# Products of the identity on TensorE ahead of the first transposes of a Mamba and mixture-of-experts block

## The edit

TensorE multiplies the identity by itself 64 times after the wait for the identity and gate_w, waits for the variance, and multiplies it 12 times more. The results go to the bank `po`, are read by nobody, and are overwritten by the first input projection. Nothing else is changed.

```diff
         @block.tensor
         def _(pe):
             pe.wait_ge(s_const0, 32)
+
+            def keep_running(n):
+
+                for _ in range(n):
+                    pe.matmul(po[:, 0:P], ident[:, :], ident[:, :], start=True, stop=True)
+
+            keep_running(64)
+            pe.wait_ge(s_var, 1)
+            keep_running(12)
 
             def turn_xn(c):
                 pe.wait_ge(s_xn, (c + 1) * NT)
```

## The program it belongs to

```python
xn = _layernorm(x, axis=-1)
# Mamba branch: d_in = 512, 16 states, 4 conv taps
x_, res = jnp.split(xn @ W_in, [d_in], axis=-1)
u = silu(causal_depthwise_conv(x_, conv_w) + conv_b)
delta, Bm, Cm = jnp.split(u @ W_x, [64, 80], axis=-1)
delta = softplus(delta @ W_dt + b_dt)
y = selective_scan(u, delta, -exp(A_log), Bm, Cm, D)
mamba = (y * silu(res)) @ W_out
# experts: the best 3 of 15 for each token, and one shared expert
scores = softmax(xn @ gate_w.T)
w, idx = top_k(scores, 3)
moe = sum_k w_k / sum(w) * geglu_expert[idx_k](xn) + shared_expert(xn)
out = x + mamba + moe
```

## Baseline

| what | value |
|---|---|
| profiled execution | 1357.19 us, span 1355.2 us |
| busy share of the span | DVE 94%, PE 85%, ACT 73%, POOL 71% |
| identity and gate_w, issue to landing | 0.76 us + 1.9 us, 1.21 us + 2.0 us |
| variance ready (L1281) | 21.13 us + 0.19 us |
| first TensorE instruction | 24.08 us |
| first scan drive on VectorE (L1179) | 98.56 us |

### Its profile

The page is one execution under the profiler, slowest core; times in us unless marked ns, Lnnn a source line. Parts: engine busy times, 40 slices in busy tenths (PEclk is TensorE's granted clock), DMA queues, the critical chain, the costliest instruction groups (busy, mean ns, idle before and its releaser), DMA issues. The chain is left out here.

```text
span 1355.2 us, 19799 instructions
## 1 busy us (share of the span) xinstructions
PE 1150.4 (85%) x5740; PEld 870.6 (64%) x5740; DVE 1279.4 (94%) x1665; ACT 984.0 (73%) x1810; POOL 967.3 (71%) x511
## 2 busy tenths in 40 slices
PE   2927999799997988799888989799888989898875
PEld 2604666466655766677767767677766777676764
DVE  7599999999999999999999999999999998999993
ACT  1526566365664788898798888998898898987871
POOL 0204788989984558787787877777778777787885
PEclk9858999899998999999899989999899999899999
DMA  9794546667554567677776677668676676767751
GB/s 336 300 409 166 165 160 197 231 208 205 185 193 163 189 200 204 204 217 211 208 224 192 213 205 230 187 207 214 205 236 194 199 205 207 227 191 213 210 195 16
DMA packets 124506, 281.91 MB, mean 208 GB/s; under 512 B 16928, under 2 KB 66224, under 8 KB 124272
## 3 DMA queue, kind: packets, MB, share of 16 engines
q1 hardware_dynamic: 94240, 231.63, 52.1%
q0 software_dynamic: 29296, 45.88, 14.4%
q10 hardware_dynamic: 864, 3.15, 0.6%
HBM read 222.69 MB, written 61.57 MB: 210 GB/s over the span
## 5 line engine op out<-in xcount | busy, mean ns | idle before, releaser
L1105 POOL TENSOR_TENSOR scanbuf<-scanbuf,spreadbuf 128x1024 f32<-128x1024 f32 x255 | 637.2, 2499 | 251.9 <-DVE y L1179 246.0
L1189 DVE TENSOR_TENSOR_SCAN scanbuf<-scanbuf,state,y 128x512 f32<-128x512 f32 x384 | 468.5, 1259 | 0.0
L879 ACT ACTIVATE scanbuf<-region,am 128x512 f32<-128x512 f32 x512 | 340.2, 715 | 108.8 <-DVE scanbuf L1189 62.4
L1179 DVE TENSOR_TENSOR y<-region,spreadbuf 128x512 f32<-128x512 f32 x512 | 370.9, 767 | 0.0
L688 PE MATMUL y<-ident,scanbuf 128*128 128x128 f32 x2048 | 279.2, 281 | 65.3 <-POOL scanbuf L1105 64.6
L688 PEld LDWEIGHTS y<-ident,scanbuf 128*128 128x128 f32 x2048 | 241.0, 145 | 115.3 <-POOL scanbuf L1105 90.5
L644 PE MATMUL fh<-moebuf,wp 128*128 128x256 f32 x992 | 256.8, 405 | 31.2 <-ACT moebuf L891 29.2
L1116 POOL DMA_INDIRECT out<-moebuf,iy x124 | 226.6, 1827 | 40.9 <-issue 12.4
L644 PEld LDWEIGHTS fh<-moebuf,wp 128*128 128x128 f32 x992 | 193.6, 202 | 84.5 <-ACT moebuf L891 40.1
L1189 DVE TENSOR_TENSOR_SCAN scanbuf<-scanbuf,y 128x512 f32<-128x512 f32 x128 | 148.5, 1199 | 0.3 <-ACT scanbuf L879 0.3
L1095 POOL DMA_INDIRECT slot_inputs<-moebuf,slot x96 | 112.6, 1173 | 22.5 <-issue 22.2
(11 more groups left out here) (143 smaller groups left out, 1434.1 us busy)
## 6 DMA issues: line engine op xcount, KB each, us to landing
spreadbuf<-bc_rows SPq DMA_DIRECT2D x256, 512.0 KB, 4.7
wp<-in_packs SPq DMA_DIRECT2D x62, 514.0 KB, 5.5
moebuf<-slot_inputs SPq DMA_DIRECT2D x62, 258.0 KB, 5.3
wp<-in_packs SPq DMA_DIRECT2D x62, 257.0 KB, 5.0
slot_inputs<-gatedbuf POOLq DMA_DIRECT2D x17, 903.0 KB, 22.8
region<-in_x SPq DMA_DIRECT2D x4, 1024.0 KB, 9.4
xn_rows<-region SPq DMA_DIRECT2D x8, 512.0 KB, 5.2
xa<-in_x SPq DMA_DIRECT2D x8, 512.0 KB, 6.6
```

Source lines behind the costliest of these rows:

```text
L879: e = sa.activation(dA[q % DAR][:, i, :], delta[:, d, :], ACT.Exp, scale=am[:, at:at + 1])
L1105: gp.tensor_tensor(hC[q % 3], h[q % 3], Cb[k % 2], ALU.mult).then_inc(s_hC, 1)
L1179: dv.tensor_tensor(dBu[i][:, :], du[:, d, :], Bb[k % 2][:, i, :], ALU.mult).then_inc(s_dBu, 1)
L1189: dv.tensor_tensor_scan(h[q % 3][:, i, :], dA[q % DAR][:, i, :], dBu[i][:, :], 0.0 if first else state[:, at:at + 1], ALU.mult, ALU.add).t ...
```

## Expected

TensorE was taken to bound the opening, with VectorE waiting 4.09 us for the last logits and the gain reaching the end. Savings of 1.6 + 1.2 - 0.5 = 2.3 us gave 1357.4 us, range 1354.2 to 1360.2.

## On the chip

The edit hardly moved the run time (-0.31%).

The changed kernel takes 1354.43 us (median of 19 runs, 1349.29 to 1358.08), the kernel before 1359.77 us (19 runs, 1354.27 to 1362.78). The ratio is 0.9969 with an interval of 0.9958 to 0.998, so the change gains 4.2 us (2.7 to 5.7, as 0.0042 and 0.002 of 1359.77); between the medians it is 5.3 us. The profiled execution took 1355.38 us.

A forecast was written before the change was run, and what follows sets the result against it.

The forecast's parts named there:

- the forecast's most likely case: Whole kernel: time changes by no more than 0.2% either way, chance 0.53.
- The way: Opening: TensorE runs warm from the turns on, the last logits come sooner, and the gain reaches the scans and the end.
- the sum of 2.3 us: Opening: total forecast saving, 1.6 + 1.2 - 0.5 = 2.3 us.
- the products end at 24.4 us and delay the first turn by 0.3 us: Before the turns: 64 products end near 21.3 us, twelve more take 3.1 us, ending 0.3 us after the turn could start.
- The feared case: Opening: clock not granted, 76 products at 0.5 us end near 41 us, kernel about 1376 us; slower by over 0.2%, chance 0.09.
- the 1.6 us saved by the first projection: Opening, turns before the first projection: they run warm instead of at half clock and save about 1.6 us.
- The other two terms, 1.2 and -0.5: First projection and later turns regain 1.2 us of half-clock loss; in the logits an earlier clock fall costs some 0.5 us.

## Afterwards

### Why the prediction was right, and where its sum was off

The main cause: the 76 products have TensorE at full clock when its first real work comes, the turns (transposes of the normalised rows), and the opening, in which TensorE sets the pace, gets shorter. The opening alone, cut off before the loop, took 101.94 us without products and 96.05 us with them. With 24 products that are over 13 us before the turns, it took the same share of the whole kernel's time as without any (0.0748; 0.0709 with the 76). In whole kernels the stretch from VectorE's copy of the logits to the end took 1295.3 to 1296.7 us in five traces, so what the opening gains arrives at the end: 4.2 us (2.7 to 5.7) of 1359.77.

The time of 1354.43 us lies 0.23 us above the lower end of the range, and the forecast's most likely case, a change within 0.2%, didn't come: the gain is 0.31%. The way was right; the sum of 2.3 us lies below the interval of the gain. Its three terms, beside what three pairs of traces show, in us saved:

| | by the start of the first projection | from there to the last 32 logit records | from there to the copy of the logits | sum |
|---|---|---|---|---|
| forecast | 1.6 | 1.2 | -0.5 | 2.3 |
| whole kernels, first traces | 1.35 | -0.05 | 0.05 | 1.35 |
| whole kernels, second traces | 5.12 | 1.94 | -1.60 | 5.46 |
| opening cut off, without and with products | 4.92 | 1.52 | -0.42 | 6.02 |

- That TensorE bounds the opening and that its gain reaches the end was right. VectorE waited 3.7 us for the last logits in the fastest trace of the changed kernel, as it had waited 4.1 us in the trace of before. In the opening cut off, the copy came 6.02 us sooner and the end 6.0 us.
- That the products end at 24.4 us and delay the first turn by 0.3 us was slightly off. The 64 were to end near 21.3 us (21.05 by the forecast's own 0.25 us for one) and ended at 19.1 us: the clock rose near 6 us, after 2.8 us of products and not 3.6, and a product at full clock took 0.23 us (twelve from 21.25 to 24.04 us). TensorE then waited 2.1 us for the variance, and the turns began at 24.04 us (24.08 before). The feared case, that the clock isn't granted during the products, didn't occur.
- The mis-sized term is the 1.6 us saved by the first projection. It took one trace of before as the typical case, and that trace was a mild one: the half clock ended about 3.7 us after the first turn. In a second trace of before, and in the opening cut off without products, TensorE worked at half pace to 39.7 and 39.0 us, and the first projection started at 35.81 and 35.97 us instead of 32.67. With products it started at 30.69 to 31.32 us in all three traces.
- The other two terms, 1.2 and -0.5, were right on average only (0.9 and -0.8 us in the two pairs of whole kernels): in one trace of the changed kernel the clock fell at 30 us as before, projection and turns took 3.76 and 1.92 us, and nothing came back. In another it held, the projection took 1.96 us, and the logits were ready 3.63 us sooner; but then the clock fell in the last logits, which the second trace of before ran at full clock, and 1.60 us of the gain was lost again.

The two pairs of whole kernels gain 3.4 us on average by the copy of the logits, and the four traced executions 3.2 us in their times; both lie within the 2.7 to 5.7 us measured over many runs.

How long the half clock lasts differs from one execution to the next. With the first turn within 0.01 us of the same instant (24.08 and 24.09 us), full pace came at about 27.8 us in one trace of before and 39.7 us in the other. The Trainium skill, "TensorE: Matmul & The Clock Gate", section "What's actually happening", says that the gate's window runs freely and isn't reset by the start of a kernel, so that the same kernel counts different numbers of slow matmuls. The two traces agree that the number differs; whether the window's phase alone can make 12 us of difference, no run shows.

Left open: the opening by itself gains 5.2 us between fastest runs and 5.9 us between medians, more than the 4.2 us of the whole kernel. The fall of the clock near 30 us, which one of two whole traces of the changed kernel shows and the one trace of the cut doesn't, cost about 3.4 us (0.7 in the logits, 1.8 in the projection, 0.9 in the turns); how often it comes wasn't counted. The median of before was 1359.77 us in one session and 1357.17 us in another, and both traced executions of it took 1357.2 us; no trace shows what the slower ones do, nor what the three executions of the cut opening at 104.29 to 104.71 us do. With 24 early products alone the whole kernel gained 2.9 us (0.3 to 5.6), though the turns ran at half clock and its opening by itself gained nothing clear of the noise; why isn't settled.

### What to carry to other kernels

Where TensorE sets the pace of an opening and idles until its first input is ready, products that nobody reads can pay, if their operands are there early, if they last up to the first real matmul, and if they end no later than its input comes (the last held here and wasn't varied). What they are worth can't be read from one trace of before: the half clock lasted some 3.7 us after the first turn in one and some 15.6 us in another. Cutting the opening out and timing it by itself makes a gain of 0.3% of the whole plain, as 6% of the part.

### What was not expected of the hardware

- TensorE can be busy without a gap and stay at half pace: in the cut without products from 24.24 to 39.0 us, with turns, logits of 15 columns and most of a projection.
- The clock can rise on transposes alone: with 24 early products it rose at 26.8 us, when TensorE had done nothing but the first turns since 10.2 us.
- The granted clock of the records reads 1.00 from the start of the span until its first recorded change, at half pace too: 12 records in 2 us at 26 to 28 us without products, against 21 with them. The pace of equal instructions shows the clock there. The Trainium skill, same page, section "Seeing it yourself", warns that recorded clock events have been observed to be unreliable. In these traces the recorded changes fit the pace (0.50 with 7 records in a stretch, 1.00 with 11, in the changed kernel's first trace); it is the time before the first change that the record doesn't tell.
- The opening by itself, without products, took either 101.12 to 102.14 us or 104.29 to 104.71 us; the mean granted clock doesn't tell the two apart (0.78 to 0.83 and 0.80 to 0.83). With the products all five runs lay within 1.4 us.
